# First batch tile of a fused MLP with pair products: half passes only for its first four k-tiles

## What was changed

The first tile is no longer two visits of 16 k-tiles at 256 columns. Its first four k-tiles are done at 256 columns for the left half, then for the right half, and the other twelve at 512 columns. SP issues nearly all loads of the tile in the order in which they are used (x in four parts of four k-tiles, all 512 rows at once from the fifth k-tile on); ACT issues five x loads at the start. POOL now writes all lo parts of W1's first half, and DVE all lo parts of x. The pair matrix is filled by DVE in 16 instructions of two rows each, during k-tiles 10 and 11. There are 15 matmuls of warm-up in place of 22. Visits are renumbered (the first tile is one visit).

```diff
-WARM_UP = 22
+WARM_UP = 15
-PARTS = ((0, 4), (4, 8), (8, KT))
+HALF_K = HL_SLOTS
+PARTS = tuple((k, k + 4) for k in range(0, KT, 4))
+W_WITH = {4: (5,), 5: (6,), 6: (7,), 7: (8,), 8: (9,), 9: (10,), 10: (11,), 11: (12,), 12: (13,), 13: (14, 15)}
+TURN_WITH = {4: (6, 7), 5: (8,), 6: (9,), 7: (10, 11), 8: (12, 13), 9: (14, 15)}
+FILL_WITH = {10: range(0, 16, 2), 11: range(16, NF - 1, 2)}
...
 # SP
             load_w1(0, 0)
-            load_part(sp, 0, 0, (0, 1))
-            for k in range(1, X_PART1_AT):
+            load_part(sp, 0, (1,))
+            for k in range(1, HALF_K):
                 load_w1(0, k)
...
+            load_part(sp, 1, (0, 1))
+            load_w1(0, HALF_K)
+            for piece in range(2, len(PARTS) + 1):
+                load_part(sp, piece, QUARTERS)
+                for k in range(*PARTS[piece - 1]):
+                    if k > HALF_K:
+                        load_w1(0, k)
...
 # POOL
-            lo_of_w1(0, 0)
-            for k in range(1, KT):
...
-                pool.tensor_tensor(x_hl[:, k % HL_SLOTS, 1, 0:HB], turned_slot(True, k)[:, 0:HB],
-                                   x_hl[:, k % HL_SLOTS, 0, 0:HB].bitcast(FP32), ALU.subtract).then_inc(x_lo, 1)
-            fill_c()
+            for k in range(KT):
+                lo_of_w1(0, k)
...
 # ACT
-            load_part(act, 0, 0, (2, 3))
+            load_part(act, 0, (0, 2, 3))
+            load_part(act, 1, (2, 3))
...
+            hi_of_w1(0, 0)
+            for k in range(HALF_K):
+                hi_of_half(0, k, turned_a, x_hi_a)
+                if k + 1 < HALF_K:
+                    hi_of_w1(0, k + 1)
+            for k in range(HALF_K):
+                hi_of_half(1, k, turned, x_hi)
+                if k == HALF_K - 2:
+                    hi_of_w1(0, HALF_K)
+            for k in range(HALF_K, KT):
+                hi_of_x(0, k, True)
+                for w in W_WITH.get(k, ()):
+                    hi_of_w1(0, w)
...
 # PE
+            def half_tile(cols, hi_ready, lo_ready, done, first, weights=None):
+                for k in range(HALF_K):
...
+                    for m in range(MT):
+                        wc = slice(m * P, (m + 1) * P)
+                        mm = three(ps[m][:, cols], w_hl[:, k, 0, wc], w_hl[:, k, 1, wc],
+                                   x_hl[:, k, 0, cols], x_hl[:, k, 1, cols], first and k == 0, False)
+                    mm.then_inc(done, 1)
...
-            tile1(0, cols=slice(0, HB), weights=0, reuse_banks=False)
-            tile1(1, cols=slice(HB, NT), reuse_banks=False, turn_constants=True)
-            tile1(2, pairs=0, weights=1)
+            half_tile(COLS[0], x_hi_a, x_lo_a, pe_steps_a, True, weights=0)
+            half_tile(COLS[1], x_hi, x_lo, pe_steps, False)
+            tile1(0, weights=0, k_from=HALF_K, turn_constants=True)
+            tile1(1, pairs=0, weights=1)
...
 # DVE
+            def first_tile():
+                turn_first(0, 0)
+                turn_first(1, 0)
+                for k in range(HALF_K):
+                    lo_of_half(0, k, x_hi_a, x_lo_a)
+                    turn_first((k + 2) % HALF_K, (k + 2) // HALF_K)
+                for k in range(HALF_K):
+                    lo_of_half(1, k, x_hi, x_lo)
+                    if k + 2 < HALF_K:
+                        turn_first(k + 2, 1)
+                turn_first(HALF_K)
+                turn_first(HALF_K + 1)
+                for k in range(HALF_K, KT):
+                    lo_of_x(0, k, True)
+                    for kk in TURN_WITH.get(k, ()):
+                        turn_first(kk)
+                    if k in FILL_WITH:
+                        fill_c(FILL_WITH[k])
...
```

More of the change, by code:

```diff
@@ L54 @@
 HB = NT // 2
-HALVES = (slice(0, BLKS // 2), slice(BLKS // 2, BLKS))
-V_B = TILES + 1
+V_B = TILES
 V_END = V_B + TILES
 LAG = HL_SLOTS
-WARM_UP = 22
+WARM_UP = 15
 NC = NF * (NF - 1) // 2
[L61 to L65, removed]
+HALF_K = HL_SLOTS
+HALVES = (slice(0, BLKS // 2), slice(BLKS // 2, BLKS))
+COLS = (slice(0, HB), slice(HB, NT))
+PARTS = tuple((k, k + 4) for k in range(0, KT, 4))
+PART_OF = [i for i, (lo, hi) in enumerate(PARTS) for _ in range(lo, hi)]
+W_WITH = {4: (5,), 5: (6,), 6: (7,), 7: (8,), 8: (9,), 9: (10,), 10: (11,), 11: (12,), 12: (13,), 13: (14, 15)}
+TURN_WITH = {4: (6, 7), 5: (8,), 6: (9,), 7: (10, 11), 8: (12, 13), 9: (14, 15)}
+FILL_WITH = {10: range(0, 16, 2), 11: range(16, NF - 1, 2)}
+C_SUM_AT, C_SPREAD_AT = 12, 13
+C_TURN_AT = KT - 4
+PAR_AT = KT - 7
+RELU_AT = 2
+QUARTERS = (0, 2, 1, 3)
 W_AHEAD, W_LEAD = 4, 3
-RELU_AT = 2
-X_HALF1_AT = 6
-LEFT_AT = 5
 LEFT, RIGHT = slice(0, NT // 2), slice(NT // 2, NT)
-PARTS = ((0, 4), (4, 8), (8, KT))
-PART_OF = [i for i, (lo, hi) in enumerate(PARTS) for _ in range(lo, hi)]
 TURNED_EARLY = KT // 2
@@ L157, in build @@
         ps_right = ps[7][:, 0:HB]
-        x_part = [[sem(f"x_part{h}{i}") for i in range(len(PARTS))] for h in range(2)]
-        x_first = sem("x_first")
+        x_part = [sem(f"x_part{i}") for i in range(len(PARTS) + 1)]
         x_left = sem("x_left")
@@ L178, in build @@
         turned = sem("turned")
+        turned_a = sem("turned_a")
         x_hi = sem("x_hi")
+        x_hi_a = sem("x_hi_a")
         x_lo = sem("x_lo")
+        x_lo_a = sem("x_lo_a")
         w_hi = sem("w_hi")
@@ L241, in w1_rows, with load_part, load_x, reload_x @@
             return W1[P * lo:P * hi, 0:HALF].rearrange("(a t e) n -> t a e n", t=hi - lo, e=DK)[k - lo]
-        def load_part(eng, half, part, quarters):
-            lo, hi = PARTS[part]
+        def load_part(eng, piece, quarters):
+            lo, hi = PARTS[max(piece - 1, 0)]
+            groups = HALVES[piece] if piece < 2 else slice(0, BLKS)
             wide = 32 * (hi - lo)
             for q in quarters:
[L248 to L252, removed]
+                eng.dma_start(x_raw[32 * q:32 * q + 32, groups, 32 * lo:32 * hi],
+                              x_v[0, :, groups, P * lo + q * wide:P * lo + (q + 1) * wide]).then_inc(x_part[piece], 16)
+        def load_x(eng, n, quarters, done, cols=slice(0, NT)):
             for q in quarters:
-                eng.dma_start(x_raw[32 * q:32 * q + 32, groups, cols],
-                              x_v[n, :, groups, q * NT + cols.start:q * NT + cols.stop]).then_inc(done, 16)
-        def reload_x(eng, v, n, quarters, done=x_loaded, groups=slice(0, BLKS)):
+                eng.dma_start(x_raw[32 * q:32 * q + 32, :, cols],
+                              x_v[n, :, :, q * NT + cols.start:q * NT + cols.stop]).then_inc(done, 16)
+        def reload_x(eng, v, n, quarters):
             eng.wait_ge(turned, v * KT)
-            load_x(eng, n, quarters, done, groups)
+            load_x(eng, n, quarters, x_loaded)
         block = ctx.enter_context(nc.Block())
@@ L271, in load_w1, with load_parameters @@
                 sp.dma_start(w_stage(w, k), w1_rows(w, k)).then_inc(w_loaded[k], 16)
+            def load_parameters():
+                for i, v in enumerate((b1, g1, beta1)):
+                    sp.dma_start(par_rows[i * K2:(i + 1) * K2, :],
+                                 v.rearrange("(m p) -> m p", p=P)).then_inc(par_loaded, 16)
+                for i, v in enumerate((b2, g2, beta2)):
+                    sp.dma_start(par_rows[3 * K2 + i * M2:3 * K2 + (i + 1) * M2, :],
+                                 v.rearrange("(m p) -> m p", p=P)).then_inc(par_loaded, 16)
@@ L284, in _ @@
+            load_w1(0, HALF_K)
[4 more added lines that the diff above has]
+                        load_w1(0, k)
+                if piece == 3:
                     sp.dma_start(wc_pairs, Wc[HO:HO + NC, :].rearrange("a o -> o a").to_broadcast([P, NC])
                                  ).then_inc(c_loaded, 16)
-            for part in range(len(PARTS)):
-                load_part(sp, 1, part, (0, 1))
@@ L288, in _ @@
[L288 to L295, removed]
+                    load_parameters()
@@ L305, in _ @@
             sp.wait_ge(c_split, 2)
+            sp.wait_ge(par_turned, 1)
             for k in range(TILES, KT):
                 load_w1(1, k)
-            reload_x(sp, TILES - 1, TILES - 2, (0, 1))
-            reload_x(sp, TILES, TILES - 1, (0, 1))
+            with sp.Fori(2, TILES) as n:
+                reload_x(sp, n, n, (0, 1))
             reload_x(sp, V_B, 0, (0, 1))
@@ L344, in _ @@
             pool.memset(row(setup[:, 2:TILES, :]), 0.0).then_inc(pool_set, 1)
[L346 to L355, removed]
+            pool.memset(c_raw[:, :], 0.0).then_inc(pool_set, 1)
             def lo_of_w1(w, k):
@@ L408, in hi_of_w1, with hi_of_half, hi_of_x @@
                 act.copy(w_hl[:, k, 0, :], w_stage(w, k)).then_inc(w_hi, 1)
-            def hi_of_x(v, k, many, cols=slice(0, NT), first=False):
+            def hi_of_half(half, k, ready, done):
+                act.wait_ge(ready, k + 1)
+                act.copy(x_hl[:, k, 0, COLS[half]], turned_slot(True, k)[:, COLS[half]]).then_inc(done, 1)
+            def hi_of_x(v, k, many):
```

(140 more changed lines are left out.)

70 lines of the change are left out of this document (19 added, 51 removed).

## The computation

```python
gram = jnp.einsum('bnd,bmd->bnm', x, x)
pairs = gram[:, _IU, _JU]                       # 496 pairs, upper triangle
flat = x.reshape(x.shape[0], -1)                # 2048 x 2048
h = _batchnorm(jax.nn.relu(flat @ W1 + b1), g1, beta1)   # W1: 2048 x 1024
h = _batchnorm(jax.nn.relu(h @ W2 + b2), g2, beta2)      # W2: 1024 x 512
hof = h @ W3 + b3
inter = jnp.concatenate([hof, pairs], axis=1)
return inter @ Wc + bc
```

## Where the time went without the edit

| what | value |
|---|---|
| median of 3 runs | 488.35 us |
| the profiled execution's own time | 487.89 us |
| its span in the trace | 486.2 us |
| PE busy | 480.1 us (99%), 2360 instructions |
| PE weight loads busy | 405.8 us (83%) |
| DVE, ACT, POOL busy | 342.5, 167.5, 159.9 us |
| granted PE clock | 9 (90% or more) in all of 40 slices |
| share of the span in the chain that ended last | PE 93%, DMA 2%, SP's queue 2%, DVE 2%, ACT 1% |
| of it, the three matmuls of a product | L547 29%, L548 29%, L549 29%; the two of the pairs (L573, L574) 3% each |
| DMA | 49.06 MB in the span; 15.78 MB in the first 60 us, at 263 GB/s |

### One profiled run, no edit

The page is one execution under the profiler, slowest core; times in us unless marked ns, Lnnn a source line. Parts: engine busy times, 40 slices in busy tenths (PEclk is TensorE's granted clock), DMA queues, the critical chain, the costliest instruction groups (busy, mean ns, idle before and its releaser), DMA issues.

```text
span 486.2 us, 7369 instructions
## 1 busy us (share of the span) xinstructions
PE 480.1 (99%) x2360; PEld 405.8 (83%) x2360; DVE 342.5 (70%) x592; ACT 167.5 (34%) x291; POOL 159.9 (33%) x154
## 2 busy tenths in 40 slices
PE   9999999999999999999999999999999999999996
PEld 9899988888888888888888888888888888888885
DVE  2787799799768985799889625833785484542576
ACT  4652733242113222353324223322433373342321
POOL 4583699964443344677970000000000000000000
PEclk9999999999999999999999999999999999999999
DMA  8999737600690049523920391087022000000000
GB/s 216 331 265 279 215 84 187 180 0 2 140 207 0 0 110 275 158 84 102 272 40 1 81 232 35 0 178 167 0 61 112 16 1 1 0 0 0 1 1 2
DMA packets 31636, 49.06 MB, mean 101 GB/s; under 512 B 2764, under 2 KB 11128, under 8 KB 31608
## 3 DMA queue, kind: packets, MB, share of 16 engines
q1 hardware_dynamic: 20368, 31.94, 25.9%
q10 hardware_dynamic: 11240, 16.78, 14.5%
HBM read 48.70 MB, written 0.01 MB: 100 GB/s over the span
## 4 chain that ended last, share of the span: by engine, by line
PE 93%; DMA 2%; SPq 2%; DVE 2%; ACT 1%; issue 0%; DVEq 0%; ACTq 0%
PE ps L547 29%; PE ps L548 29%; PE ps L549 29%; PE ps L573 3%; PE ps L574 3%; DMA h<-in_L_rec_W_dram 2%; SPq L271 1%; SPq L248 1%; DVE sum_in L958 0%; PE ps L625 0%; DVE st L900 0%; ACT x_raw L533 0%; DVE w_hl L768 0%; PE ps L659 0%; ACT w_hl L408 0%
## 5 line engine op out<-in xcount | busy, mean ns | idle before, releaser
L547 PE MATMUL ps<-x_hl,w_hl 128*128 128x512 f32 (+1 forms) x576 | 211.1, 366 | 1.3 <-POOL x_hl L380 1.2
L548 PE MATMUL ps<-x_hl,w_hl 128*128 128x512 f32 (+1 forms) x576 | 210.5, 365 | 0.0
L549 PE MATMUL ps<-x_hl,w_hl 128*128 128x512 f32 (+1 forms) x576 | 210.4, 365 | 0.0
L547 PEld LDWEIGHTS ps<-x_hl,w_hl 128*128 128x128 f32 x576 | 108.6, 189 | 19.5 <-issue 1.8
L549 PEld LDWEIGHTS ps<-x_hl,w_hl 128*128 128x128 f32 x576 | 108.6, 189 | 17.5
L548 PEld LDWEIGHTS ps<-x_hl,w_hl 128*128 128x128 f32 x576 | 108.6, 189 | 17.3
L414 ACT CAST x_hl<-xT 128x512 fp32r<-128x512 f32 (+1 forms) x96 | 55.9, 585 | 149.4 <-PE ps L549 76.8
L731 DVE TENSOR_TENSOR x_hl<-xT,x_hl 128x512 fp32r<-128x512 f32 (+1 forms) x89 | 63.2, 711 | 47.0 <-ACT x_hl L414 45.2
L369 POOL TENSOR_TENSOR xT<-xT,x_hl 128x512 f32<-128x512 f32 x32 | 43.5, 1358 | 36.1 <-DVE x_hl L731 36.1
L363 POOL TENSOR_TENSOR w_hl<-h,w_hl 128x512 fp32r<-128x512 f32 x33 | 50.0, 1520 | 15.2 <-ACT w_hl L408 14.5
L414 ACT CAST x_hl<-h 128x512 fp32r<-128x512 f32 (+1 forms) x48 | 26.4, 550 | 81.8 <-PE ps L574 73.2
(11 more groups left out here) (106 smaller groups left out, 376.6 us busy)
## 6 DMA issues: line engine op xcount, KB each, us to landing
h<-in_L_rec_W_dram SPq DMA_DIRECT2D x48, 256.0 KB, 6.6
x_raw<-in_r_x_dram SPq DMA_DIRECT2D x12, 1024.0 KB, 10.1
x_raw<-in_r_x_dram ACTq DMA_DIRECT2D x12, 1024.0 KB, 16.2
x_raw<-in_r_x_dram SPq DMA_DIRECT2D x8, 256.0 KB, 9.1
x_raw<-in_r_x_dram ACTq DMA_DIRECT2D x8, 256.0 KB, 10.4
x_raw<-in_L_rec_W_dram SPq DMA_DIRECT2D x1, 2048.0 KB, 9.1
x_raw<-in_r_x_dram ACTq DMA_DIRECT2D x8, 128.0 KB, 8.0
x_raw<-in_r_x_dram SPq DMA_DIRECT2D x8, 128.0 KB, 9.0
```

Of the source, the lines that this page charges most:

```text
L547: pe.matmul(acc, w_hi_ap, x_hi_ap, start=start, stop=False)
L548: pe.matmul(acc, w_hi_ap, x_lo_ap, start=False, stop=False)
L549: return pe.matmul(acc, w_lo_ap, x_hi_ap, start=False, stop=stop)
```

## On the chip

The kernel now needs 2.4% more time.

The changed kernel takes 500.15 us (median of 4 runs, 499.14 to 501.28) against 488.25 us: a ratio of 1.0243, 95% interval 1.0208 to 1.0278. It is 11.9 us slower, where 4.1 us faster were forecast. The profiled execution took 501.28 us; its span is 499.6 us, 13.4 us more than before.

A forecast was written before the change was run, and what follows sets the result against it. PE was taken to bound the kernel; 3.6 to 5.0 us less in the first tile, plus 0.5 us from an earlier start, minus up to 1 us of waits, gave net about 4.1 us: 484.2 us, range 482.2 to 487.2.

The forecast's parts named there:

- so loads should hold: First tile from the fifth k-tile on: a 2.7 us step needs 0.5 MB, about 190 GB/s against 263 moved.
- PE's time decides the end: Whole kernel: PE busy 99% of the span, so the first tile's matmul savings reach the end nearly whole.
- The cost of matmuls: First tile: near 0.122 us per 256-column matmul, 0.22 to 0.23 per 512-column one; 43.9 to 45.3 us with transposes.
- the forecast 3.6 to 5.0 us: First tile: the saving from 43.9 to 45.3 us of matmuls and transposes, against about 48.9 us before.
- The start: Start of the first tile: no longer held by the warm-up, last operand written at 7.66 us against 8.11, 0.5 us gained.
- The first half pass: First tile's first half pass: up to 1 us of waits, as POOL writes W1's lo parts in 1.27 to 1.55 us each.
- The prediction's own counter-case: First tile: late loads of k-tiles 1 to 3 cost PE 3 us, DVE's filling 3 more; about 490 us.

## Looking back

### Why the prediction was wrong

**The main cause.** The change moves nearly all x loads to one queue. Each x load writes 32 of the 128 partitions (a quarter), and loads behind each other on one queue moved only about what one half of the partitions (0 to 63, or 64 to 127) takes. So the loads ran at 213 GB/s from 36 to 60 us, where the kernel before, whose two queues load both halves at once, had 282 GB/s from 36 to 48 us. Two runs of the changed kernel that split the x loads over two queues, and differ only in which quarters go to which queue, show it: with the queues on different halves 302 GB/s from 48 to 52 us and 491.67 us in all, with both on the same half 198 GB/s and 498.03 us. With one queue it was 500.15 us. Putting the one queue into the old tiling took it from 488.25 to 495.95 us. It is neither one queue as such nor small packets: on one queue, in packets of 2 KB, W1 loads over all 128 partitions moved 343 GB/s and x loads 226 GB/s. The Trainium skill's page "SBUF — State Buffer" (section "Door 1: The DMA port swizzle") puts each half on its own 8 of 16 ports, with about 218 GB/s to a half; the 205 and 207 GB/s of stretches in which only one half was written agree. The x loads of one queue moved 213 to 226 GB/s although neighbouring loads were on different halves, which fits if they run one behind the other; no trace here shows that order.

**The step that failed.** The prediction said that a step from the fifth k-tile on needs 0.5 MB in 2.7 us, about 190 GB/s, against the 263 GB/s that the first 60 us of the kernel before moved, "so loads should hold". Both sides of that comparison were wrong. The 263 GB/s was measured with two queues on different halves, and the change takes just that away. And 190 GB/s counts the first tile's own data only: the next tile needs 4 MB of x on top, by the end of the first. 4 MB of W1, 4 of x, 4 of the next x and over 0.5 MB of next weights by 52 us are some 250 GB/s from the start. The changed kernel moved 227 GB/s in its first 60 us, and 213 in the last 24 of them. PE stood 7.73 us before the next tile, and 1.36 and 1.92 us inside the first one, where DVE turns x two to three k-tiles ahead and so needs its loads that much sooner than the sum per step assumed.

**What followed from it.** After the idle 7.73 us the granted clock was 1.2 GHz, half of the full one: matmuls 0.43 us apart instead of 0.23 for twelve steps, 2.4 us more. A shorter spell of the same kind, behind a wait of 1.92 us at 38 us, cost eight steps, 1.6 us. The prediction had no term for the clock. The next tile's start came 10.4 us late; with the 2.4 us behind it that is 12.8 of the 13.4 us that the span grew. By the distances of starts, the changed first tile's 59.3 us (7.99 to 67.33) are 44.5 us of work, 1.1 us lost in the first half pass, 3.6 us at the two waits inside, 1.6 us of half clock and 7.9 us before the next tile; 0.6 us is spread over single steps.

**What held.** That PE's time decides the end held: what the first tile lost came out at the end nearly whole. The cost of matmuls held nearly too: 512 columns take 0.2265 us (0.22 to 0.23 assumed) and 256 columns 0.119 us (0.122 assumed) each, so the new first tile has 96 x 0.119 + 144 x 0.2265 + 0.5 for transposes = 44.5 us of work, within the 43.9 to 45.3 forecast. But that is only 1.7 us less than the old one by the same prices (384 x 0.119 + 0.5 = 46.2 us). The rest of the forecast 3.6 to 5.0 us came from counting the old tile's waits and slower steps (48.8 - 46.2 = 2.6 us; the forecast read 48.9 from the chain's times) as gone with the old tiling. They were not: with the loads on two queues and the next tile's x left out but for 64 KB, the new first tile took 48.7 us, 4.2 us above its work, and the kernel 489.19 us beside 487.68. So the new tiling would not have given the forecast 4 us with those loads out of the way either.

**The start.** It was forecast 0.5 us earlier with less warm-up, and was 7.99 us against 8.11. The shorter warm-up left PE idle for 1.56 us waiting for x's lo part. It neither gained nor lost enough to matter.

**The first half pass.** The forecast charged up to 1 us of waits to POOL's lo parts of W1. The size was right and the engine was not: PE lost 0.7 us behind DVE's lo part of x, and 0.4 us behind a load of the right half.

**The prediction's own counter-case.** It named late loads, but of k-tiles 1 to 3, and DVE filling the pair matrix; it gave 490 us. DVE's filling held up nothing: it began at 39.75 us, and PE ran without a wait from 38.14 us to the end of the tile. The loads that were late are those of the fifth k-tile on, and above all those of the next tile.

**What stays open.** Why the first tile still waits for x with two queues was not tried. Its loads moved 230 to 247 GB/s from 8 to 16 us against 262 to 336 before, and they are packets of 512 B behind and between the W1 loads, so packet size, order and the overlap of the queues are all candidates. Of the 4.2 us above its work in the run without the next tile's x, 2.5 us are two waits for x and 1.0 us is the first half pass. In all, with two queues, 3.4 us remain over the kernel before; leaving out the next tile's x takes away about half of that by the ratios (1.0062 to 1.0031, with intervals that overlap), and the same cut makes no difference to the kernel before (0.9997).

### What to carry to other kernels

Before loads are moved to one queue, look at which partitions each load writes: here loads of 32 partitions moved 205 to 226 GB/s on one queue and 300 or more only with two queues on different halves, so keep the two halves on two queues. A rate read from the profile belongs to the pattern that made it; when a change alters the pattern, take the rate from a stretch that is nearest to the new one (here 130 to 134 us of the kernel before, one queue with x loads alone, 205 GB/s). And count all bytes due by a deadline, the next tile's included, not those of the step alone. Take the deadline from the engine that uses a load first: here DVE turned x up to three k-tiles before PE needed it.

### What the runs showed of the hardware that was not expected

- 2 KB packets were hardly faster than 1 KB packets as long as x was loaded by one queue: 205 to 226 GB/s and 213 GB/s. With two queues on both halves, loads of mostly 1 KB packets reached 315 GB/s.
- One queue moved 343 GB/s with W1 loads over 128 partitions and 226 GB/s with x loads over 32, both in packets of 2 KB.
- The DMA share in the profile (1.07 to 1.13 of 16 engines in these stretches) is the same, 1.07, at 205 and at 305 GB/s. It shows that loads are queued, not that they are fast.
- The granted clock fell to 1.2 GHz behind a wait of PE of only 1.92 us (at 38.14 us in the changed kernel) and of 2.08 us (at 58.69 us with two queues), but not behind one of 2.21 us (at 23.13 us with two queues) or of 3.16 us (at 24.11 us with two queues on the same half). Both falls showed 0.8 and some 1.5 us after PE had started again.
- DVE's subtraction of 256 columns of x took 0.38 us at 13.04 us in the changed kernel, while POOL was idle, and 1.37 and 1.14 us at 8.70 and 10.35 us, while POOL's subtraction of W1 ran (8.50 to 11.2 us).
